# A graph layer with eight experts on one core: VectorE alone splits the weights, and mixing's order is changed

## The diff under test

In the experts, VectorE does every low part, and GpSimd only issues DMAs; the semaphore `w_end_ready` goes. VectorE's 32 rows of an expert come three to a piece in the first four pieces and five to a piece in the last four, across the borders of pieces. ScalarE and VectorE split the gathered rows (`x_hi`, `x_lo`) at the head of the last piece, not behind it. In mixing, TensorE does the second half of the aggregation before `turn_xn2`, and `attend` before the gate; ScalarE copies xn2T after the two Relus; VectorE does the logits after the sums on X.

```diff
--- before.py
+++ after.py
@@ -95,6 +95,7 @@
     WR = 4
     LEAD = WR - 1
     EARLY, LATE = LEAD + 1, 2
+    FEW, MANY = CH - 1, CH + 1
     assert SLOTS >= CAP and CH == KD and WR == NCH
 
 
@@ -303,7 +304,7 @@
         routed_ready = sem("routed_ready"); wm_ready = sem("wm_ready"); vals_step = sem("vals_step"); slot1h_ready = sem("slot1h_ready")
         map_out = sem("map_out"); map_ready = sem("map_ready"); join_out = sem("join_out"); token_ready = sem("token_ready"); slot_w_ready = sem("slot_w_ready")
         raw_in = [sem(f"raw_in{i}") for i in range(WR)]
-        w_hi_ready = sem("w_hi_ready"); w_lo_ready = sem("w_lo_ready"); w_end_ready = sem("w_end_ready"); piece_out = sem("piece_out")
+        w_hi_ready = sem("w_hi_ready"); w_lo_ready = sem("w_lo_ready"); piece_out = sem("piece_out")
         first_gathered = sem("first_gathered")
         xg_in = sem("xg_in"); xgT_out = sem("xgT_out"); x_hi_ready = sem("x_hi_ready"); x_lo_ready = sem("x_lo_ready")
         hid_out = sem("hid_out"); pre_ready = sem("pre_ready"); hid_hi_ready = sem("hid_hi_ready")
@@ -363,7 +364,6 @@
                     if not last_one or ahead < NP:
 
                         sp.wait_ge(w_lo_ready, e * NP + (c + LEAD + 1))
-                        sp.wait_ge(w_end_ready, e * NP + (c + LEAD + 1))
                         load_piece(e + ahead // NP, ahead % NP)
 
             for c in range(WR):
@@ -372,7 +372,6 @@
             sp.dma_start(xn2_rows[(T - 1) * TP:, :], xn2_t[:]).then_inc(xn2_stored, 16)
             for c in range(LEAD):
                 sp.wait_ge(w_lo_ready, c + 1)
-                sp.wait_ge(w_end_ready, c + 1)
                 load_piece(0, WR + c)
             expert(0, False)
             with sp.Fori(1, NE - 1) as e:
@@ -462,21 +461,11 @@
                     g.indirect_dma_start(out=out, out_offset=bass.IndirectOffsetOnAxis(ap=token[0:n, e, c:c + 1], axis=0),
                                          in_=y[0:n, c, :], in_offset=None, compute_op=ALU.add).then_inc(y_stored, 16)
 
-            def split_end(k):
-                c = k % WR
-                pool.wait_ge(w_hi_ready, k * CH + (CH - 1))
-                g.tensor_tensor(parts[:, c, 1, CH - 2, :], raw[:, c, CH - 2, :], parts[:, c, 0, CH - 2, :].bitcast(F32), ALU.subtract)
-                pool.wait_ge(w_hi_ready, k * CH + CH)
-                g.tensor_tensor(parts[:, c, 1, CH - 1, :], raw[:, c, CH - 1, :], parts[:, c, 0, CH - 1, :].bitcast(F32),
-                                ALU.subtract).then_inc(w_end_ready, NP - NCH + 1 if k % NP == LEAD + NCH - 1 else 1)
-
             pool.wait_ge(xn2_stored, 16 * T)
             gather(0)
             pool.sem_inc(first_gathered, 1)
             pool.wait_ge(x2_stored, 16 * T)
             for e in range(NE):
-                for c in range(NCH):
-                    split_end(e * NP + c + LEAD)
                 if e < NE - 1:
                     pool.wait_ge(xgT_out, e * 2 + 2)
                     gather(e + 1)
@@ -681,13 +670,13 @@
                     normalizer(t + 1)
                 pe.wait_ge(agg_parts, t * 2)
                 aggregate(t, 0)
-                turn_xn2(t - 1)
                 if not last_one:
                     spread(t + 1)
                 aggregate(t, 1)
+                turn_xn2(t - 1)
+                attend(t)
                 pe.wait_ge(xn2T_ready, t)
                 gate(t - 1)
-                attend(t)
 
 
             pe.wait_ge(gt_ready, 2)
@@ -799,7 +788,6 @@
             def expert(e, first, last_one):
                 for c in range(NP):
                     pe.wait_ge(w_lo_ready, e * NP + (c + 1))
-                    pe.wait_ge(w_end_ready, e * NP + (c + 1))
                     if c == 0:
                         pe.wait_ge(x_hi_ready, e * 2 + 2)
                         pe.wait_ge(x_lo_ready, e * 2 + 2)
@@ -963,13 +951,13 @@
                     widen(t + 1)
                     act.wait_ge(agg_out, t * 2 + 1)
                     at_hi(t + 1, 0)
-                if not first:
-                    take_xn2(t - 1)
                 if left > 1:
                     next_q(t + 2)
                 act.wait_ge(agg_out, t * 2 + 2)
                 av(agg_neg[:], PG[0:TP, :], ACT.Relu, scale=-1.0).then_inc(agg_parts, 1)
                 av(agg_pos[:], PG[0:TP, :], ACT.Relu).then_inc(agg_parts, 1)
+                if not first:
+                    take_xn2(t - 1)
                 if left > 0:
                     at_hi(t + 1, 1)
 
@@ -1041,6 +1029,8 @@
                 if not first:
                     cross_y(e - 1)
                 for c in range(NP):
+                    if c == NP - 1 and not last_one:
+                        x_hi(e + 1)
                     for j in range(CH):
                         q = CH * c + j
                         if not last_one or c + LEAD < NP:
@@ -1059,11 +1049,8 @@
                         slot_weights(c - 1 - LATE + EARLY, PX[1])
                     if first and LATE <= c < LATE + NE - EARLY:
                         slot_copy(c - LATE + EARLY, PX[0])
-                    if c == NP - 1 and not last_one:
-                        x_hi(e + 1)
-
-
-            act.nop().then_inc(w_end_ready, LEAD)
+
+
             act.nop().then_inc(pre_ready, 3)
             act.nop().then_inc(y_ready, 2)
             act.nop().then_inc(y_free, 1)
@@ -1301,8 +1288,6 @@
                 if not last_one:
                     at_lo(t + 1, 0)
                     divide_q(t + 1)
-                if not first:
-                    logits(t - 1)
                 dve.wait_ge(agg_parts, t * 2 + 1)
                 dve.wait_ge(x2_step, t * 5 + 1)
                 v.scalar_tensor_tensor(out=xt, in0=agg_neg[:], scalar=alpha_neg[:, 0:1], in1=xt, op0=ALU.mult, op1=ALU.add).then_inc(x2_step, 1)
@@ -1312,6 +1297,8 @@
                 dve.wait_ge(x2_step, t * 5 + 3)
                 dve.wait_ge(mix_out, t + 1)
                 v.tensor_tensor(xt, xt, PM[0:TP, :], ALU.add).then_inc(x2_step, 1)
+                if not first:
+                    logits(t - 1)
                 wait_apart(x2_step, t * 5 + 4)
                 v.bn_stats(stats[:, 0, :], xt).then_inc(x2_step, 1)
                 wait_apart(x2_step, t * 5 + 5)
@@ -1492,13 +1479,19 @@
 
             PH, PX, PO = (bank[0], bank[1], bank[4]), (bank[2], bank[3]), (*bank[5:8], bank[4])
 
-            def split_lo(e, c, j, rows):
-
-                if j < rows:
-                    dve.wait_ge(w_hi_ready, (e * NP + c) * CH + (j + 1))
-                    low = v.tensor_tensor(parts[:, c % WR, 1, j, :], raw[:, c % WR, j, :], parts[:, c % WR, 0, j, :].bitcast(F32), ALU.subtract)
-                    if j == rows - 1:
-                        low.then_inc(w_lo_ready, 1)
+            def split_lo(e, c, j):
+
+                dve.wait_ge(w_hi_ready, (e * NP + c) * CH + (j + 1))
+                low = v.tensor_tensor(parts[:, c % WR, 1, j, :], raw[:, c % WR, j, :], parts[:, c % WR, 0, j, :].bitcast(F32), ALU.subtract)
+                if j == CH - 1:
+                    low.then_inc(w_lo_ready, 1)
+
+            def split_rows(e, rows, last_one):
+
+                for row in rows:
+                    c = LEAD + row // CH
+                    if not last_one or c < NP:
+                        split_lo(e + c // NP, c % NP, row % CH)
 
             def x_lo(e):
                 for h in range(2):
@@ -1530,6 +1523,8 @@
                 if not first:
                     add_y(e - 1)
                 for c in range(NP):
+                    if c == NP - 1 and not last_one:
+                        x_lo(e + 1)
                     for j in range(CH):
                         q = CH * c + j
                         if c < NCH:
@@ -1541,21 +1536,20 @@
                         if 0 < c <= NCH and j == 0:
                             hid_lo(e, q - 2)
                         if c < NCH and j > 0:
-                            split_lo(e, c + LEAD, j - 1, CH - 2)
-                        if c >= NCH and (not last_one or c + LEAD < NP):
-                            split_lo(e + (c + LEAD) // NP, (c + LEAD) % NP, j, CH)
+                            split_rows(e, (c * FEW + j - 1,), last_one)
+                        if c >= NCH:
+                            at = NCH * FEW + (c - NCH) * MANY + j
+                            split_rows(e, (at, at + 1) if j == CH - 1 else (at,), last_one)
                     if c == 1 and not first:
                         take_y(e - 1)
                     if first and LATE < c <= LATE + NE - EARLY:
                         tokens(c - 1 - LATE + EARLY, PX[1])
                     if first and LATE - 1 <= c < LATE - 1 + NE - EARLY:
                         slot_hot(c + 1 - LATE + EARLY)
-                    if c == NP - 1 and not last_one:
-                        x_lo(e + 1)
 
             def first_lo(c, rows):
                 for j in rows:
-                    split_lo(0, c, j, CH)
+                    split_lo(0, c, j)
 
             slot_hot(0)
             slot_hot(1)
```

## The computation

```python
def ffn(x):                                     # T = 1250, D = 512, NE = 8, cap = 187
    probs = softmax(x @ gate_w.T + gate_b)
    topw, topi = top_k(probs, 2)
    wm = where(routed, w_te, -1.0)              # weight of token t for expert e
    sel_w, sel_idx = top_k(wm.T, cap)
    xg = x[sel_idx]
    h = gelu(einsum('ecd,edh->ech', xg, w1) + b1[:, None, :])
    out = einsum('ech,ehd->ecd', h, w2) + b2[:, None, :]
    return zeros.at[sel_idx].add(out * sel_w[..., None])

xn = layernorm(x)
x = x + gnn(xn, edges, W, alpha) + mix(xn)      # gnn: leaky segment sum of weighted h[src]; mix: linear attention
x = x + ffn(layernorm(x))
```

## The kernel as it stood

| | before |
|---|---|
| median of 3 runs | 709.06 us |
| the profiled execution | 709.33 us |
| its span | 707.6 us |
| PE busy | 629.3 us (89%) |
| DVE (VectorE) busy | 549.3 us (78%) |
| ACT (ScalarE) busy | 336.4 us (48%) |
| POOL (GpSimd) busy | 161.2 us (23%) |
| mixing, one tile | 11.33 us |
| the experts' products | from about 375 to 694 us |

### One profiled run, no edit

The page is one execution under the profiler, slowest core; times in us unless marked ns, Lnnn a source line. Parts: engine busy times, 40 slices in busy tenths (PEclk is TensorE's granted clock), DMA queues, the critical chain, the costliest instruction groups (busy, mean ns, idle before and its releaser), DMA issues.

```text
span 707.6 us, 14040 instructions
## 1 busy us (share of the span) xinstructions
PE 629.3 (89%) x4512; PEld 561.5 (79%) x4512; DVE 549.3 (78%) x1245; ACT 336.4 (48%) x718; POOL 161.2 (23%) x182
## 2 busy tenths in 40 slices
PE   2999999999999999953378999999999999999993
PEld 2877777877867777741258899999999999999992
DVE  4499999999655656549877959798897979798851
ACT  1522111111254333323016758686886968586841
POOL 4500000000000000010013404445361625345341
PEclk9699999999999999975558999999999999999997
DMA  8900000000001111043043564957667695949511
GB/s 228 262 3 1 0 0 0 0 0 0 2 7 52 49 38 58 29 161 134 0 153 118 195 233 124 306 201 238 228 223 243 206 304 178 309 150 278 181 23 22
DMA packets 43934, 87.37 MB, mean 123 GB/s; under 512 B 2509, under 2 KB 2672, under 8 KB 43907
## 3 DMA queue, kind: packets, MB, share of 16 engines
q1 hardware_dynamic: 40367, 80.80, 34.3%
q0 software_dynamic: 3072, 6.13, 4.2%
q10 hardware_dynamic: 468, 0.10, 0.1%
HBM read 78.85 MB, written 8.18 MB: 123 GB/s over the span
## 4 chain that ended last, share of the span: by engine, by line
PE 55%; DVE 24%; issue 10%; DVEq 3%; ACT 3%; DMA 1%; POOL 1%; SPq 0%; ACTq 0%; POOLq 0%
PE bank L795 17%; PE bank L796 12%; PE bank L667 6%; PE bank L578 5%; PE bank L550 3%; DVE pre L1537 3%; DVE parts L1499 3%; DVE hid L1512 3%; PE bank L526 2%; DVEq L1161 2%; PE bank L598 2%; PE bank L593 2%; DMA raw_qk<-in_L_mix_W_qkv_dram 1%; DVE key1h L1142 1%; DVE slot1h L1483 1%
## 5 line engine op out<-in xcount | busy, mean ns | idle before, releaser
L1014 ACT ACTIVATE parts<-raw 128x512 fp32r<-128x512 f32 x256 | 142.3, 618 | 32.6 <-PE bank L796 30.3
L795 PE MATMUL bank<-xgT,parts 128*128 128x376 f32 x512 | 151.5, 339 | 3.2 <-DVE pre L1537 1.8
L795 PE MATMUL bank<-hid,parts 128*128 128x376 f32 x512 | 152.0, 338 | 1.4 <-DVE pre L1537 1.4
L796 PE MATMUL bank<-xgT,parts 128*128 128x256 f32 x512 | 143.9, 281 | 0.0
L796 PE MATMUL bank<-hid,parts 128*128 128x256 f32 x512 | 143.9, 281 | 0.0
L1499 DVE TENSOR_TENSOR parts<-raw,parts 128x512 fp32r<-128x512 f32 x192 | 122.8, 681 | 24.2 <-ACT parts L1014 23.0
L795 PEld LDWEIGHTS bank<-xgT,parts 128*128 128x128 f32 x512 | 97.2, 190 | 4.1 <-DVE pre L1537 2.3
L795 PEld LDWEIGHTS bank<-hid,parts 128*128 128x128 f32 x512 | 96.2, 188 | 3.7 <-DVE pre L1537 3.2
L796 PEld LDWEIGHTS bank<-xgT,parts 128*128 128x128 f32 x512 | 98.6, 193 | 0.0
L796 PEld LDWEIGHTS bank<-hid,parts 128*128 128x128 f32 x512 | 96.7, 189 | 0.0
L468 POOL TENSOR_TENSOR parts<-raw,parts 128x512 fp32r<-128x512 f32 x32 | 41.3, 1291 | 179.0 <-ACT parts L1014 179.0
(11 more groups left out here) (245 smaller groups left out, 924.6 us busy)
## 6 DMA issues: line engine op xcount, KB each, us to landing
raw<-in_L_ffn_w_dram SPq DMA_DIRECT2D x64, 1024.0 KB, 5.9
out_dram<-X SPq DMA_DIRECT2D x10, 250.0 KB
xn_rows<-xn_t SPq DMA_DIRECT2D x10, 250.0 KB
X<-in_x_dram SPq DMA_DIRECT2D x1, 2240.0 KB
raw_qk<-in_L_mix_W_qkv_dram SPq DMA_DIRECT2D x1, 2048.0 KB, 9.2
raw_g<-in_L_gnn_W_dram SPq DMA_DIRECT2D x1, 1024.0 KB, 18.5
Wv<-in_L_mix_W_qkv_dram SPq DMA_DIRECT2D x1, 1024.0 KB, 21.7
Wo<-in_L_mix_W_out_dram SPq DMA_DIRECT2D x1, 1024.0 KB, 21.7
```

Of the source, the lines that this page charges most:

```text
L795: mm(ps[:, 0:2 * SLOTS], parts[:, slot, 0, row, cols], moving, start=start, stop=False, skip_group_check=True)
L796: return mm(ps[:, 0:WIDE], parts[:, slot, 1, row, cols], moving[:, 0:WIDE], start=False, stop=stop, skip_group_check=True)
L1014: av(parts[:, c % WR, 0, j, :], raw[:, c % WR, j, :], ACT.Copy).then_inc(w_hi_ready, 1)
```

## Timing with the edit

Run time went down by 1.2%.

The changed kernel took 703.1 us (median of 4 runs, 698.96 to 703.75), against 708.93 us for the kernel before (4 runs, 708.28 to 711.69): a ratio of 0.9883, 95% interval 0.9847 to 0.992. The gain is 1.2%, which is clear of the noise. The profiled execution took 702.91 us, its span is 701.2 us.

The account below looks back on a forecast made before the run. The prediction took TensorE to bound the experts, and in mixing its own work plus two waits for VectorE and ScalarE. Gains of 1.3 + 0.7 + 3.6 = 5.6 us off 709.06 gave 703.4 us, range 700.0 to 707.5.

Parts of the forecast that it names:

- Interference of GpSimd and VectorE: Experts: the engines disturb each other; about 40 us of new splits on VectorE, up to 38 us back from hid's splits.
- The forecast's way to the other side: Experts: VectorE falls behind, hid's splits get no shorter, each expert grows about 1 us; 712 us, slower 0.06.
- What the later experts gain: Seven experts after expert 0: TensorE is nearly always busy, so about 0.1 us each, 0.7 us together.
- VectorE's work: First half of an expert, up to the last reduce: falls from 19.1 us to about 17.5.
- The first expert: Expert 0, where VectorE is saturated and TensorE lacks 1.8 us in 384 to 396 us: returns about 1.3 us.
- Mixing: Mixing's loop: 0.4 us a tile over nine tiles, 3.6 us, with TensorE's own 10.77 us a tile as floor.
- the two named moves: Mixing: attend ahead of the gate and no logits before the sums let bn_stats start about 0.5 us sooner.

## Afterwards

### Why the prediction was right in its time, and where its steps were not

The forecast was 703.4 us, and 703.1 us was measured. The sum behind it was 5.6 us of gain. In the trace the gains are 9.5 us, and a loss that was not foreseen takes 3.1 us of them back. That the two numbers lie 0.3 us apart is therefore luck: a gain that was put too low and a loss that was left out nearly cancel. The forecast also gave "faster" a chance of 0.72 and "same" 0.22. The gain of 1.2% is clear of the noise but small: if a kernel counts as faster only from 2% on, this one is the same, and so was the forecast's own 703.4 us.

**The main cause.** Two things that held VectorE up are gone: in the experts, GpSimd's subtractions beside its own; in mixing, a wait for the gate ahead of sums that don't need it. TensorE now waits less for VectorE. With the experts' part changed alone the kernel took 703.2 us (ratio 0.9898), with mixing's order changed alone 706.2 us (0.9942), and with both 703.1 us (0.9883). By these medians mixing's order seems to add nothing to the experts' part. By the traces the two add: the span of 707.6 us falls by 6.1 us with the experts' part and by 4.6 us with mixing's, which would leave 696.9 us, and the fastest execution with both has a span of 697.2 us. The profiled one, at 701.2 us, has two losses at a lower clock, told below, of 3.1 and of about 1 us.

**Interference of GpSimd and VectorE: right.** The prediction read the 1.12 us of hid's split, against 0.53 us in the clear, as the two engines disturbing each other, and expected 38 us of VectorE's time back for 40 us of new splits. The traces show 37.4 and 40.4 us. What shows the interference is the run in which GpSimd subtracts on scratch tiles that nobody reads: hid's split goes from 537 back to 1005 ns, a later expert from 38.65 to 42.80 us, and the kernel takes 737.3 us. The forecast's way to the other side, splits of hid that don't get shorter, had priced this at about 1 us an expert; it cost 4.15 us. The Trainium skill, page "SBUF — State Buffer", section "SBUF: two separate sides", states an exclusive lock on a pair of ports that the two engines share, taken by a VectorE operation with two inputs in SBUF when GpSimd reads SBUF. The trace agrees: the operations with both inputs in SBUF grew (0.53 to 1.39 us, 0.68 to 1.76 us), and the reduce from PSUM kept its 0.53 to 0.55 us.

**What the later experts gain: the step that failed.** The prediction gave them 0.1 us each, 0.7 us together, since TensorE looked 99.4% busy. Six of them gained 0.5 us and the last 0.3 us, 3.26 us in the seven. Before the change every later expert had one hole at the border of its halves: the fourth product writes a bank that the first half used, and waited for a reduce that VectorE did late, because two splits of hid had taken 1.39 and 1.18 us. A window of 40 us hides such a hole, and so does the list of waits, which booked 0.2 us of it: no matmul started for 0.51 us where 0.12 is normal. The period between equal events in successive experts, 39.15 against 38.65 us, shows all of it. In the first half VectorE's work did fall, as the prediction had said: by 1.2 us (20.45 to 19.24 us busy, from the expert's first operation on VectorE to its last reduce), where 1.6 us was expected. What it missed is that TensorE was waiting for the end of that work.

**The first expert: right in cause, too low in size.** 1.3 us was expected and 1.49 us came, but that closeness is chance too. VectorE was saturated there, and TensorE's hole of 1.8 us is gone. With the experts' part changed alone the first expert gained 2.54 us (49.30 to 46.76 us). TensorE's granted clock was then 0.57 over the expert's first 4 us and 1.00 over the next four, much as before the change (0.52 and 1.00). In the profiled execution with both parts it was 0.50 and 0.75, which took about 1 us back. Why it rose later there stays open.

**Mixing: right in size, and mostly by one of the two named moves.** 3.6 us was expected, 3.54 us came. The prediction named two moves, the logits behind the sums and the attention ahead of the gate. In a tile in the middle the logits alone do it: with only them moved, a tile takes 10.96 us, against 11.33 us before and 10.95 us with the whole order. They wait for the gate, and stood in VectorE's queue ahead of sums that needed nothing of the gate. From the first tile's sum to the last tile's they bring 2.8 us (100.33 to 97.55); the rest, 0.7 us, comes at the first and last tile and only with the other moves, of which the attention is one. Those were not tried one by one.

**Behind the last tile: not foreseen.** From the last sum to routing the time fell from 7.77 to 6.51 us; 0.88 us of it is the last normalisation of X, which took 1.43 us beside a memset of GpSimd before the change and 0.55 us after it. The other 0.4 us did not come back with mixing's order alone (6.88 us). With only the logits moved nothing was gained here (7.77 us).

**The clock: not foreseen.** In the profiled execution of the changed kernel TensorE's granted clock is 0.66 from 190 to 200 us, and everything behind it is 3.1 us late. The instructions up to there are the same as before the change. Of the eight profiled executions four have this fall: two of the changed kernel, the one with GpSimd on scratch tiles, and the kernel before with only the logits moved. The kernel before, mixing's order alone, the experts' part alone, and the changed kernel with the gathered rows put back do not have it. In a second series the changed kernel was at 699.2 us once and at 702.9 to 704.9 us five times, the kernel before at 708.3 to 715.0 us. What makes the clock fall, and whether the change makes it more frequent, stays open.

**The gathered rows at the head of the last piece: no part in it.** With them put back behind it the kernel took 701.3 us, and an expert the same 38.65 us.

### What to carry to other kernels

Moving work from GpSimd to a VectorE that looks full can cost nothing where the two block each other: compare one operation's shortest and mean time before believing the sum. In a loop, take the period between equal events of successive rounds, since a hole of half a microsecond is lost in a busy share and half lost in the waits. When a forecast comes out to the microsecond, compare its terms one by one with the trace before trusting it. An operation that waits for another engine goes behind those in its queue that don't.

### What the runs showed of the hardware that was not expected

The blocking can fall on either engine. VectorE's normalisation of the last tile started 0.20 us ahead of GpSimd's memset in both traces, and paid in one and not in the other. Before, then after (timelines):

```profile
310.89 1.43 DVE L1272 TENSOR_SCALAR xn_t<-X,stats,rstd 125x512 f32<-125x512 f32 x1
311.09 0.94 POOL L439 MEMSET xg<- 96x1024 f32 x1
```

```profile
310.45 0.55 DVE L1259 TENSOR_SCALAR xn_t<-X,stats,rstd 125x512 f32<-125x512 f32 x1
310.65 1.23 POOL L438 MEMSET xg<- 96x1024 f32 x1
```

Where VectorE took 0.55 us the memset took 1.23, and where the memset took 0.94 us VectorE took 1.43. The kernels with mixing as before and the one with only the logits moved had 1.43 us, those with the whole new order 0.55 us. What decides it was not tried.

A short wait of TensorE can cost more than itself. With GpSimd kept busy on scratch tiles, TensorE waited 2.13 us for VectorE, and from 526 to 530 us, when it worked without a pause, its granted clock was 0.57 (1.00 in the four us before the wait, and again from 530 us on), near the lower of its two levels (1.2 of 2.4 GHz). The hole of 0.5 us in the experts before had no such consequence: the clock was 1.00 from 460 to 500 us.
